# Two-branch layer on eight cores: score unit into the queries, half of the denominators on ACT, another order on POOL

## The chip, the cores and the metric

One Trainium2 chip. The program runs on all 8 cores, each with 512 of the 4096 rows as its own. The time is that of the slowest core in microseconds; less is better.

## What is computed

`x = LN(x0)` of 4096 rows by 256 feeds two branches, and the output is their sum with `x0`. The first is an attention of 16 heads of 16 columns, whose projections and weights are rational:

```python
def _yat_dense(x, w, b, alpha):
    dot = x @ w
    dist = sum(x * x) + sum(w * w) - 2.0 * dot
    return (dot * dot / (dist + EPS) + b) * scale(alpha)
attn = einsum(q, k); sq = attn * attn
nsum = sum(q * q) + sum(k * k)          # per query and head, both of the same row
w = softmax(sq / (nsum - 2.0 * sq + EPS))
out = einsum(w, v) @ wo + bo
```

The second branch is two layers of local attention over windows of 128 rows with rotary factors, each followed by a gated network of 682 hidden columns.

## The kernel before, in words

Three stages follow each other: the projections (0 to some 165 us), the attention with the second branch woven in, and the end. Each engine's instructions are written by hand in one order; semaphores join them.

**Projections** (`*_project`). `UNITS` lists 34 units: for each of 8 groups of 512 rows the products for k and v in two halves of 128 columns, and for the first group, the core's own, q as well. Slot `m` of a loop brings unit `m` in, and older units follow two to four slots behind: PE `dots`, ACT `squares`, DVE `distances` (L421) and inverses, POOL `pairs` (L294) and `quotient` (L302, L311), ACT `finish`. A unit of q or k is then split into three bf16 parts: ACT copies the high part, POOL takes the rest (L321), ACT copies the middle part (L561), POOL takes the low one (L329), and SP stores the parts (L235), 3 blocks for k and 8 for q. DVE's loop also holds the normalising of later row groups, the last after slot 22. For the own rows `norms` sums squares by head on PE, and in `score_units` POOL makes `unit`, the inverse root of `nsum` with a constant in it. `after_project` is the barrier in which every engine waits for all of this.

**Attention** (`*_attend`). 64 rows of tiles (16 heads, 4 tiles of 128 queries), each with 4096 keys, are worked on in 128 half rows of 2048 columns, or 512 pieces of 512. PE multiplies a piece (`scores`, L876) into one of three rotating PSUM banks; ACT squares it into `weights` with `unit` as its scale (`square`, L948). The denominator is `POLE - 1.5 s`, shrunk: POOL forms three quarters of a half row in one operation (`denominators`, L1094) and ACT the last quarter (L955, with a bias from the tile `pole`). The weights need the inverse of every denominator. POOL multiplies them into pairs (L1104), quads (L1109) and octs (L1116); DVE inverts the octs (L1005), multiplies back (L1013, L1023) and forms the weights with a running maximum (L1033); `split_top` (L1045, L1047) hands the row's maximum to PE (L885) and ACT (L958). PE transposes a piece of weights into a rotating bank and subtracts the maximum in it (L891, L895), ACT takes the exponential (L965), PE multiplies with the values (L909). The banks are used in the fixed order of `slot_table`, and each use waits for the engine that emptied the bank three uses ago.

The order is by steps `st`: PE scores piece `st + 20`, transposes piece `st - 12`, and on POOL a table says how many steps ahead of DVE's a half row's four stages stand:

```python
AHEAD = 10, 8, 6, 5
stages = sorted(zip(AHEAD, (denominators, pairs, quads, octs)), key=lambda stage: stage[0])
```

There are 8 tiles for weights, 4 each for pairs and quads and 3 for octs. The second branch (`*_ffn`) is woven into every engine's order by `advance`, so many slots a step; on POOL it is the seam of the transposed input (`f_xT`, L1902, L1909), the factors of the norms (L75 to L90) and the rotations of `f_shared` (L1952 to L1980).

Of the kernel before, what the change touches and what calls it, by code (L numbers as in the profile page):

```python
# [160 lines left out]
OWN_SPLITS = split_units(START[OWN_G])  # L161


def project_tensors(nc, ctx):

    def sb(name, shape, dt=F32):
# [29 lines left out]
    w_squares x_norm xT x_sq dot_sq dist_base y high mid y_sq  # L196
    w_sums_ps x_turned dot x_sums norm_ps sums_taken sums_turned
    sel rstd unit y0 rest0 low filled"""


def sp_project(sp, dram, t, keep, s, xload, fw, fs):
# [54 lines left out]
    for m in sorted(range(NU), key=lambda m: m if UNITS[m][1] == "v" else m + 1.5):  # L256
        if UNITS[m][1] != "v":
            store_parts(split_units(m))
        else:
            store_values(m)  # L260
        if m == START[NG - 2]:
            store_xn(0, T - halo, halo)


def pool_project(pool, const, t, s, keep, tc, a, fw, fs):
# [4 lines left out]
    def head_select():  # L270
# [75 lines left out]
    row_factors(1)  # L346
    set_ffn_constants(pool, fw, fs)
    for m in range(NU + 4):
# [6 lines left out]
        if 3 <= m < NU + 3 and UNITS[m - 3][1] != "v":  # L355
            rest(split_units(m - 3))
        if m >= 4 and UNITS[m - 4][1] != "v":
            low(split_units(m - 4))
# [4 lines left out]
def dve_project(dve, t, keep, s, xload):  # L363
# [97 lines left out]
    for m in range(NU + 2):  # L461
# [18 lines left out]
def act_project(act, t, s):  # L480
# [104 lines left out]
def pe_project(pe, const, t, s):  # L585
# [61 lines left out]
    def norms(k):  # L647
# [3 lines left out]
        if k == 0:  # L651
# [19 lines left out]
    for m in range(NU):  # L671
# [10 lines left out]


def after_project(eng, s):

# [1482 lines left out]
```

## Time and profile before

| what | value |
|---|---|
| time, median of 3 runs | 1274.97 us (1274.77 to 1275.14) |
| profiled execution: span, slowest core | 1271.8 us |
| spans of the 8 cores | 1266.3 to 1271.8 us |
| median of die 0 / die 1 | 1268.5 us, clock 0.958 / 1268.4 us, clock 0.960 |
| instructions | 26960 |

The profiled execution leaves its span, from the first to the last instruction of a core; the runs are timed from outside and are a few us longer. Busy shares are of the span. A chain of waits is followed back from the last instruction, at each step to what released it. In a group of instructions the numbers are the count, busy us, mean ns of one, and the idle time ahead of them with what ended it. POOL is GpSimd, ACT ScalarE, DVE VectorE, PE TensorE, SP the engine that issues the DMAs.

### The profile page before, as it was taken

The page shows a single profiled execution, that of the slowest core. Times are in us where ns is not written, and L with a number is a line of the kernel's source. Part 1 is how long each engine was busy: PE and PEld are TensorE (multiplying, and loading weights), DVE is VectorE, ACT ScalarE, POOL GpSimd, SP SyncE. Part 2 cuts the span into 40 slices and gives each one's busy share as a digit, 9 for nine tenths or more (in the row PEclk, how much of TensorE's full clock was granted, in tenths as well). Part 3 has the DMA queues.
Part 4 walks back from the last instruction along what each step waited for, and adds up shares of the span by engine and source line. Part 5 has one row for each costly group of instructions (what it writes and reads, how often), then busy time and mean ns, then how long its engine had stood idle before and what let it go on. Part 6 is the DMA issues. An engine that isn't in the chain of part 4 may idle for free.

```text
span 1271.8 us, 26960 instructions; the slowest of 8 cores (1266.3 to 1271.8 us)
## 1 busy us (share of the span) xinstructions
PE 1110.2 (87%) x9520; PEld 721.2 (57%) x9520; DVE 1043.1 (82%) x1632; ACT 978.3 (77%) x2051; POOL 1069.6 (84%) x1194
## 2 busy tenths in 40 slices
PE   5677446789999999999898899989899999899888
PEld 4344203456656666666576566556566576566565
DVE  5999927869888988797796898888898897978882
ACT  4688756678887888878787888887788878878753
POOL 5688959998898898987979969899997988989921
PEclk9888858889999999999999999999999999999988
DMA  7565642010102010110112021302010201010002
GB/s 212 170 145 126 161 115 62 1 54 11 53 7 62 7 36 29 31 29 28 42 27 90 7 80 27 109 1 64 5 49 11 59 10 53 7 54 7 1 1 67
DMA packets 88762, 67.17 MB, mean 53 GB/s; under 512 B 54366, under 2 KB 77364, under 8 KB 88628
## 3 DMA queue, kind: packets, MB, share of 16 engines
q1 hardware_dynamic: 88628, 65.45, 18.9%
q8 instruction: 76, 1.25, 0.4%
q14 instruction: 58, 0.48, 0.1%
HBM read 45.89 MB, written 19.53 MB: 51 GB/s over the span
## 4 chain that ended last, share of the span: by engine, by line
PE 51%; ACT 15%; POOL 12%; DVE 10%; issue 9%; SPq 2%; DMA 2%; DVEq 0%; ACTq 0%; POOLq 0%
PE rotating_ps L891 12%; PE out_ps L909 7%; PE rotating_ps L876 6%; PE rotating_ps L895 5%; ACT weights_T L965 5%; PE second_ps L1525 4%; PE second_ps L1395 4%; PE second_ps L1484 3%; ACT weights L948 3%; PE second_ps L1568 2%; ACT f_sim L1657 2%; DVE weights L1033 2%; POOL pair L1104 2%; DVE inverse_ps L1005 2%; POOL weights L1094 1%
## 5 line engine op out<-in xcount | busy, mean ns | idle before, releaser
L965 ACT ACTIVATE weights_T<-rotating_ps 128x512 f32<-128x512 f32 x512 | 313.9, 613 | 143.4 <-PE rotating_ps L895 137.8
L948 ACT ACTIVATE weights<-rotating_ps,score_unit 128x512 f32<-128x512 f32 x512 | 360.7, 710 | 11.0 <-PE rotating_ps L876 11.0
L891 PE MATMUL rotating_ps<-ident,weights 128*128 128x128 f32 x2048 | 323.9, 281 | 25.6 <-ACT weights_T L965 21.0
L1104 POOL TENSOR_TENSOR pair<-weights 128x1024 f32<-128x1024 f32 x128 | 302.6, 2364 | 3.3 <-DVE inverse_ps L1023 1.8
L891 PEld LDWEIGHTS rotating_ps<-ident,weights 128*128 128x128 f32 x2048 | 234.1, 143 | 108.8 <-ACT weights_T L965 38.8
L1005 DVE RECIPROCAL inverse_ps<-oct 128x256 f32<-128x256 f32 x128 | 224.1, 1751 | 51.9 <-POOL oct L1116 51.9
L876 PE MATMUL rotating_ps<-k_stack,q_stack 128*128 128x512 bf16 x512 | 200.3, 395 | 56.6 <-DMA k_stack<-scratch_kstack 29.6
L1033 DVE CUSTOM_DVE_ANT_1 weights<-weights,inverse_ps,row_top 128x1024 f32<-128x1024 f32 x192 | 237.9, 1239 | 2.0
L1094 POOL TENSOR_SCALAR weights<-weights 128x1536 f32<-128x1536 f32 x128 | 188.6, 1474 | 21.2 <-ACT weights L948 10.5
L895 PE MATMUL rotating_ps<-top_row,minus_ones 128*128 128x512 bf16 x512 | 195.7, 382 | 0.0
L1023 DVE TENSOR_TENSOR inverse_ps<-inverse_ps,pair 128x512 f32<-128x512 f32 x256 | 177.7, 694 | 1.7
L1109 POOL TENSOR_TENSOR quad<-pair 128x512 f32<-128x512 f32 x128 | 163.3, 1275 | 7.2
L909 PE MATMUL out_ps<-weights_T,head_values 128*32 128x128 f32 x4096 | 166.2, 280 | 1.1 <-ACT out_T L969 1.1
L909 PEld LDWEIGHTS out_ps<-weights_T,head_values 128*32 128x32 f32 x4096 | 97.0, 109 | 88.8 <-issue 66.1
L876 PEld LDWEIGHTS rotating_ps<-k_stack,q_stack 128*128 128x128 bf16 x512 | 49.9, 98 | 121.4 <-ACT weights_T L965 54.0
L1013 DVE TENSOR_TENSOR inverse_ps<-inverse_ps,quad 128x512 f32<-128x512 f32 x128 | 89.6, 700 | 13.7 <-DVE row_top L1033 0.5
L1116 POOL TENSOR_TENSOR oct<-quad 128x256 f32<-128x256 f32 x128 | 93.3, 729 | 7.8
L955 ACT ACTIVATE weights<-weights,pole 128x512 f32<-128x512 f32 x128 | 94.1, 735 | 0.0
L1395 PE MATMUL second_ps<-f_wqkv,f_xT 128*128 128x512 f32 x148 | 75.2, 632 | 10.0 <-POOL f_xT L1909 6.6
L1033 DVE CUSTOM_DVE_ANT_1 weights<-weights,inverse_ps 128x1024 f32<-128x1024 f32 x64 | 78.0, 1219 | 1.6
L1525 PE MATMUL second_ps<-f_sim,f_w 128*128 128x128 f32 x480 | 67.4, 287 | 1.4 <-ACT f_v L1640 1.3
L1525 PEld LDWEIGHTS second_ps<-f_sim,f_w 128*128 128x128 f32 x480 | 58.2, 184 | 12.1 <-issue 3.6
(226 smaller groups left out, 1739.6 us busy)
## 6 DMA issues: line engine op xcount, KB each, us to landing
k_stack<-scratch_kstack SPq DMA_DIRECT2D x128, 96.0 KB, 2.2
scratch_values<-values SPq DMA_DIRECT2D x16, 512.0 KB, 4.5
head_values<-scratch_values SPq DMA_DIRECT2D x16, 512.0 KB, 3.6
scratch_kstack<-part SPq DMA_DIRECT2D x48, 128.0 KB
x_tiles<-in_x SPq DMA_DIRECT2D x8, 512.0 KB, 8.8
k_stack<-scratch_kstack SPq DMA_DIRECT2D x64, 64.0 KB, 2.2
f_wqkv<-in_wqkv SPq DMA_DIRECT2D x4, 768.0 KB, 7.4
f_w<-in_w SPq DMA_DIRECT2D x4, 682.0 KB
```

Source lines behind the costliest of these rows:

```text
L876: pe.matmul(out[:, :], qst[n % 4][:, :], kst[:, j * G:(j + 1) * G], start=True, stop=True).then_inc(s["filled"], 1)
L891: pe.matmul(out[:, j * P:(j + 1) * P], score_piece(t, 8 * n + g)[:, j * P:(j + 1) * P], const["ident"][:, :], start=(j == 0), stop=False, ...
L895: pe.matmul(out[:, :].rearrange("p (j q) -> p j q", j=4), t["minus"][:, :], t["mrow"][n % 2][:, :].unsqueeze(1).broadcast_to([P, 4, P]), s ...
L909: mm = pe.matmul(ops[j * VW:(j + 1) * VW, 0:P], va[(n // NT) % 2][:, keys, :], pt[m % NPT][:, j * P:(j + 1) * P], start=(g == 0), stop=(g ...
L948: act.activation(score_piece(t, 8 * n + j), bank(("S", 8 * n + j))[:, :], ACT.Square, scale=keep["unit"][:, tile, h:h + 1]).then_inc(s["em ...
L965: act.activation(pt[m % NPT][:, :], bank(("T", m))[:, :], ACT.Exp).then_inc(s["emptied"], 1)
L1005: dve.reciprocal(inv[1][:, 0:Q8], p8[k % NOCT][:, :]).then_inc(s["oct_inv"], 1)
L1023: dve.tensor_tensor(inv[1 - c][:, :], inv[0][:, :], other, ALU.mult).then_inc(s["pair_inv"], 1)
L1033: dve.tensor_tensor_reduce(d, d, inv[1 - c][:, :].unsqueeze(1).broadcast_to([P, 2, Q4]), 0.5 * POLE * SHRINK, top[:, n % 4, at - 1:at] if ...
L1094: pool.tensor_scalar(d[:, 0:HALF - G], d[:, 0:HALF - G], -1.5 * SHRINK, POLE * SHRINK, ALU.mult, ALU.add).then_inc(s["denoms"], 1)
L1104: pool.tensor_tensor(p2[k % NPROD][:, :], d[:, 0:Q2], d[:, Q2:HALF], ALU.mult).then_inc(s["pairs"], 1)
L1525: mm = pe.matmul(out[0:mc, at * P:(at + 1) * P], w1[:, c, part * HID + c0:part * HID + c0 + mc], hT[:, c, :], start=(c == 0), stop=(c == D ...
```

## The change

**The unit goes into the queries.** `finish_q` writes the own queries to a new f32 tile `yat_q` and sums their norms; they are not split there. When `unit` is done, PE transposes it (`units_turn`), DVE copies it (`take_units`), and PE spreads it over each head's 16 rows by a product with a constant (`units_spread`, `head_spread`). In the slots of units 19 and 21, which are v units and have no split, DVE multiplies the queries by it (`scale_q`), and the usual split follows. The squares of the scores then have no scale.

**The denominators.** ACT forms half a half row, two pieces in one operation, with bias and scale as constants of the instruction; POOL forms the other half. The tile `pole` goes.

**POOL's order.** Octs stand 3 steps ahead instead of 5.

```diff
--- before.py
+++ after.py
@@ -146,19 +146,25 @@
     return sum(TG * (g1 - g0) + 2 for g0, g1 in BATCHES[:batch])
 
 
-def split_units(m):
-
-    return sum(u[1] != "v" for u in UNITS[:m])
+Q_SLOTS = [START[4] + 1, START[4] + 3]
+SPLIT_AT = {**{m: u for m, u in enumerate(UNITS) if u[1] == "k"},
+            **{Q_SLOTS[u[2]]: u for u in UNITS if u[1] == "q"}}
+SPLIT_ORDER = sorted(SPLIT_AT)
+SPLITS = len(SPLIT_ORDER)
+
+
+def splits_before(m):
+
+    return sum(at < m for at in SPLIT_ORDER)
 
 
 def parts_stored(k):
 
-    splits = [u[1] for u in UNITS if u[1] != "v"]
-    return 16 * sum(len(STORED[splits[i]]) for i in range(k % 3, k + 1, 3))
-
-
-SPLITS = split_units(NU)
-OWN_SPLITS = split_units(START[OWN_G])
+    return 16 * sum(len(STORED[SPLIT_AT[SPLIT_ORDER[i]][1]]) for i in range(k % 3, k + 1, 3))
+
+
+OWN_NORMS = sum(u[1] != "v" for u in UNITS[:START[OWN_G]])
+UNITS_TURN, UNITS_SPREAD = NORMS_SUMMED + 6, Q_SLOTS[0]
 
 
...
@@ -279,6 +286,17 @@
         pool.affine_select(out=own, in_=own, compare_op=ALU.is_ge, fill=0.0, base=DH - 1,
                            pattern=[[DH, HPC]], channel_multiplier=-1).then_inc(s["sel"], 1)
 
+    def head_spread():
+
+        spread = t["sel_T"][:, :, :]
+        pool.memset(spread, 1.0).then_inc(s["spread_set"], 1)
+        pool.wait_ge(s["spread_set"], 1)
+        pool.affine_select(out=spread, in_=spread, compare_op=ALU.is_ge, fill=0.0, base=0,
+                           pattern=[[P, DC], [1, P]], channel_multiplier=-DH).then_inc(s["spread_set"], 1)
+        pool.wait_ge(s["spread_set"], 2)
+        pool.affine_select(out=spread, in_=spread, compare_op=ALU.is_ge, fill=0.0, base=DH - 1,
+                           pattern=[[-P, DC], [-1, P]], channel_multiplier=DH).then_inc(s["spread_set"], 1)
+
     def row_factors(batch):
 
         tiles, base = slice(*(TG * g for g in BATCHES[batch])), RSQRT_OPS * batch
...
         dve.wait_ge(s["nsum"], OWN_G)
         dve.tensor_scalar(t["nsum"][:, :, :], t["nsum"][:, :, :], EPS, None, ALU.add).then_inc(s["nsum"], 1)
+
+    def take_units():
+
+        dve.wait_ge(s["units_turned"], 1)
+        dve.tensor_copy(t["uT"][:, :], t["norm_ps"][0:H, :]).then_inc(s["units_taken"], 1)
+
+    def scale_q(m):
+
+        k, c = SPLIT_ORDER.index(m), SPLIT_AT[m][2]
+        dve.wait_ge(s["units_spread"], c + 1)
+        dve.wait_ge(s["yq"], c + 1)
+        dve.wait_ge(s["rest0"], k - 1)
+        dve.tensor_tensor(t["y"][:, k % 2, :], t["norm_ps"][:, :], t["yq"][:, c, :], ALU.mult).then_inc(s["yq_scaled"], 1)
 
     row_stats(0, 0)
     scales()
@@ -475,6 +507,10 @@
             take_sums()
         if m == NORMS_SUMMED:
             norm_sums()
+        if m == UNITS_TURN:
+            take_units()
+        if m - 2 in Q_SLOTS:
+            scale_q(m - 2)
 
 
 def act_project(act, t, s):
...
@@ -537,23 +574,44 @@
     def finish(m):
 
         g, n, c = UNITS[m]
-        k, i = split_units(m), "qk".index(n)
-        b = k % 2
+        k = SPLIT_ORDER.index(m)
+        b, done = k % 2, sum(u[1] == "k" for u in UNITS[:m])
         act.wait_ge(s["y0"], m + 1)
         if k >= 2:
             act.wait_ge(s["rest0"], k - 1)
-        if k < 2:
-            act.wait_ge(s["w_sums"], 4)
         act.activation(y[:, b, :], dsq[:, m % ND, :], ACT.Identity, bias=t["bcol"][n][:, c:c + 1],
-                       scale=t["scale"][:, i:i + 1]).then_inc(s["y"], 1)
+                       scale=t["scale"][:, 1:2]).then_inc(s["y"], 1)
+        act.wait_ge(s["y"], done + 1)
+        split_high(k)
+        if g < OWN_G:
+            square_norms(DC + done, y[:, b, :])
+
+    def finish_q(m):
+
+        c = UNITS[m][2]
+        act.wait_ge(s["y0"], m + 1)
+        act.wait_ge(s["w_sums"], 4)
+        act.activation(t["yq"][:, c, :], dsq[:, m % ND, :], ACT.Identity, bias=t["bcol"]["q"][:, c:c + 1],
+                       scale=t["scale"][:, 0:1]).then_inc(s["yq"], 1)
+        act.wait_ge(s["yq"], c + 1)
+        square_norms(c, t["yq"][:, c, :])
+
+    def square_norms(i, src):
+
+        if i >= 2:
+            act.wait_ge(s["norm_ps"], i - 1)
+        act.activation(t["ysq"][:, i % 2, :], src, ACT.Square).then_inc(s["y_sq"], 1)
+
+    def split_high(k):
+
         if k >= 3:
             act.wait_ge(s[f"parts{k % 3}_stored"], parts_stored(k - 3))
-        act.wait_ge(s["y"], k + 1)
-        act.activation(parts[0][:, k % 3, :], y[:, b, :], ACT.Copy).then_inc(s["high"], 1)
-        if k < OWN_SPLITS:
-            if k >= 2:
-                act.wait_ge(s["norm_ps"], k - 1)
-            act.activation(t["ysq"][:, b, :], y[:, b, :], ACT.Square).then_inc(s["y_sq"], 1)
+        act.activation(parts[0][:, k % 3, :], y[:, k % 2, :], ACT.Copy).then_inc(s["high"], 1)
+
+    def finish_scaled_q(m):
+
+        act.wait_ge(s["yq_scaled"], SPLIT_AT[m][2] + 1)
+        split_high(SPLIT_ORDER.index(m))
 
     def split_mid(k):
 
...
+    def units_turn():
+
+        pe.wait_ge(s["unit"], RSQRT_OPS + 1)
+        for j in range(QT):
+            tr = pe.transpose(t["norm_ps"][0:H, j * P:(j + 1) * P], t["unit"][:, j, :], ident[:, :])
+        tr.then_inc(s["units_turned"], 1)
+
+    def units_spread(c):
+
+        if c == 0:
+            pe.wait_ge(s["spread_set"], 3)
+            pe.wait_ge(s["units_taken"], 1)
+        else:
+            pe.wait_ge(s["yq_scaled"], c)
+        pe.matmul(t["norm_ps"][:, :], t["sel_T"][:, c, :], t["uT"][:, :], start=True, stop=True).then_inc(s["units_spread"], 1)
 
     pe.wait_ge(const["ready"], 2)
     weight_norms()
...
 
-AHEAD = 10, 8, 6, 5
+AHEAD = 10, 8, 6, 3
 
 POLE = 1.5 + 5.0 * 2.0 ** -23
 SHRINK = 1.0 / 16
+
+ACT_FROM = 2 * G
 
 
 def piece(m):
...
 
     def square(n, j):
-        h, tile = divmod(n, NT)
-        act.activation(score_piece(t, 8 * n + j), bank(("S", 8 * n + j))[:, :], ACT.Square,
-                       scale=keep["unit"][:, tile, h:h + 1]).then_inc(s["emptied"], 1)
-
-    def denominators(m):
-
-        d = score_piece(t, m)
-        act.wait_ge(s["emptied"], SLOT["S", m] + 1)
-        act.activation(d, d, ACT.Identity, bias=t["pole"][:, :], scale=-1.5 * SHRINK).then_inc(s["last_denoms"], 1)
+        act.activation(score_piece(t, 8 * n + j), bank(("S", 8 * n + j))[:, :], ACT.Square).then_inc(s["emptied"], 1)
+
+    def denominators(k):
+
+        d = half_row(t, k)[:, ACT_FROM:HALF]
+        act.wait_ge(s["emptied"], SLOT["S", 4 * k + 3] + 1)
+        act.activation(d, d, ACT.Copy, bias=POLE * SHRINK, scale=-1.5 * SHRINK).then_inc(s["last_denoms"], 1)
 
     def copy_row(n):
         act.activation(t["mrow"][n % 2][:, :], bank(("M", n))[:, 0:P], ACT.Copy).then_inc(s["emptied"], 1)
...
     def denominators(k):
 
         d = half_row(t, k)
-        pool.wait_ge(s["emptied"], SLOT["S", 4 * k + 2] + 1)
-        pool.tensor_scalar(d[:, 0:HALF - G], d[:, 0:HALF - G], -1.5 * SHRINK, POLE * SHRINK, ALU.mult,
+        pool.wait_ge(s["emptied"], SLOT["S", 4 * k + ACT_FROM // G - 1] + 1)
+        pool.tensor_scalar(d[:, 0:ACT_FROM], d[:, 0:ACT_FROM], -1.5 * SHRINK, POLE * SHRINK, ALU.mult,
                            ALU.add).then_inc(s["denoms"], 1)
 
     def pairs(k):
```

POOL in the projections, from slot 22 on (`dist_pairs` opens a slot; `values` and `dot_sq` are quotients, `split_rest` and the last `part` the two halves of a split). Before:

```order
L294 TENSOR_TENSOR dist_pairs<-dist 128x256
L302 TENSOR_TENSOR dot_sq<-dot_sq,dist_inv 128x512
L329 TENSOR_TENSOR part<-split_rest,part 128x512
L294 TENSOR_TENSOR dist_pairs<-dist 128x256
L311 TENSOR_TENSOR values<-dot_sq,dist_inv 128x16x16 x2
L321 TENSOR_TENSOR split_rest<-yat,part 128x512
L294 TENSOR_TENSOR dist_pairs<-dist 128x256
L302 TENSOR_TENSOR dot_sq<-dot_sq,dist_inv 128x512
L329 TENSOR_TENSOR part<-split_rest,part 128x512
```

With the change:

```order
L312 TENSOR_TENSOR dist_pairs<-dist 128x256
L320 TENSOR_TENSOR dot_sq<-dot_sq,dist_inv 128x512
L339 TENSOR_TENSOR split_rest<-yat,part 128x512
L347 TENSOR_TENSOR part<-split_rest,part 128x512
L312 TENSOR_TENSOR dist_pairs<-dist 128x256
L329 TENSOR_TENSOR values<-dot_sq,dist_inv 128x16x16 x2
L339 TENSOR_TENSOR split_rest<-yat,part 128x512
L347 TENSOR_TENSOR part<-split_rest,part 128x512
L312 TENSOR_TENSOR dist_pairs<-dist 128x256
L320 TENSOR_TENSOR dot_sq<-dot_sq,dist_inv 128x512
L339 TENSOR_TENSOR split_rest<-yat,part 128x512
L347 TENSOR_TENSOR part<-split_rest,part 128x512
```

Each slot now has a rest and a low part, where before they took turns: the splits of q lie between those of k.

POOL in the start of the attention, behind the rotations of the first window. Before:

```order
L1104 TENSOR_TENSOR pair<-weights 128x1024
L1109 TENSOR_TENSOR quad<-pair 128x512
L1094 TENSOR_SCALAR weights<-weights 128x1536
L1116 TENSOR_TENSOR oct<-quad 128x256
L1104 TENSOR_TENSOR pair<-weights 128x1024
L1919 TENSOR_TENSOR f_rope<-f_rope_in,f_qk_scales 128x256
L1109 TENSOR_TENSOR quad<-pair 128x512
L1094 TENSOR_SCALAR weights<-weights 128x1536
L1909 COPY f_xT<-f_xT 128x1
```

With the change:

```order
L1185 TENSOR_TENSOR pair<-weights 128x1024
L1197 TENSOR_TENSOR oct<-quad 128x256
L1190 TENSOR_TENSOR quad<-pair 128x512
L1175 TENSOR_SCALAR weights<-weights 128x1024
L1185 TENSOR_TENSOR pair<-weights 128x1024
L1197 TENSOR_TENSOR oct<-quad 128x256
L2000 TENSOR_TENSOR f_rope<-f_rope_in,f_qk_scales 128x256
L1190 TENSOR_TENSOR quad<-pair 128x512
L1175 TENSOR_SCALAR weights<-weights 128x1024
L1990 COPY f_xT<-f_xT 128x1
```

The oct stands behind the pair of the next half row instead of ahead of it, and between pair and quad.

## Rows read from the trace of the kernel before

**Rows 1.** Page, part 1: busy us (share of the span) xinstructions.
```profile
PE 1110.2 (87%) x9520; PEld 721.2 (57%) x9520; DVE 1043.1 (82%) x1632; ACT 978.3 (77%) x2051; POOL 1069.6 (84%) x1194
```
**Rows 2.** Chain of waits by line: 174 to 235, 400 to 800, 800 to 1000 us.
```profile
by line: POOL pair L1104 22.7%; POOL weights L1094 16.9%; POOL quad L1109 12.4%; POOL oct L1116 8.3%; issue 7.7%; DMA k_stack<-scratch_kstack 6.1%; ACT weights L948 4.0%; PE rotating_ps L891 3.4%; PE rotating_ps L876 2.5%; ACT weights L955 
...
by line: PE rotating_ps L891 18.3%; PE out_ps L909 10.3%; PE rotating_ps L876 8.4%; PE rotating_ps L895 7.6%; ACT weights_T L965 7.2%; PE second_ps L1525 7.0%; PE second_ps L1395 5.0%; issue 4.2%; ACT weights L948 4.1%; PE second_ps L1568 3
...
by line: issue 11.3%; PE rotating_ps L891 9.7%; PE out_ps L909 5.5%; PE rotating_ps L876 5.0%; PE rotating_ps L895 4.0%; PE second_ps L1395 3.9%; PE second_ps L1484 3.6%; ACT weights_T L965 3.5%; POOL pair L1104 3.5%; POOL weights L1094 2.9
```
**Rows 3.** Busy time in two stretches, core 5; columns as its head names them.
```profile
240.00:300.00 60.00, 53.56 (x497) 33.89 (x497) 46.58 (x68) 47.51 (x104) 57.00 (x56) 0.94 0.11 30
400.00:500.00 100.00, 95.91 (x878) 62.82 (x876) 86.10 (x137) 83.40 (x178) 86.68 (x102) 1.00 0.12 37
```
**Rows 4.** Timeline of POOL, projections: start us, duration us, line, operation, wait ahead.
```profile
122.62 0.73 POOL L294 TENSOR_TENSOR dist_pairs<-dist 128x256 f32<-128x256 f32 x1 [1.15 <-DVE dist L421]
...
162.63 1.15 POOL L329 TENSOR_TENSOR part<-split_rest,part 128x512 bf16<-128x512 f32 x1 [0.74 <-ACT part L561]
```
**Rows 5.** Groups of instructions by line, and one row of SP's timeline.
```profile
L329 POOL TENSOR_TENSOR part<-split_rest,part 128x512 bf16<-128x512 f32 x18 | 20.9, 1163 | 0.7 <-ACT part L561 0.7
L561 ACT ACTIVATE part<-split_rest 128x512 bf16<-128x512 f32 x18 | 11.3, 629 | 22.7 <-POOL split_rest L321 22.1
...
48.46 12.07 SPq L235 DMA_DIRECT2D scratch_qstack<-part  x16
```
**Rows 6.** Groups of instructions, shapes apart: prices for POOL and ACT.
```profile
L1094 POOL TENSOR_SCALAR weights<-weights 128x1536 f32<-128x1536 f32 x128 | 188.6, 1474 | 21.2 <-ACT weights L948 10.5
...
L88 POOL TENSOR_SCALAR f_rtmp<-f_rtmp 128x16 f32<-128x16 f32 x33 | 6.7, 204 | 2.9
...
L518 ACT ACTIVATE dot_sq<-dot_ps,yat_scale 128x512 f32<-128x512 f32 x16 | 10.8, 674 | 1.8 <-PE dot_ps L627 1.8
L520 ACT ACTIVATE dot_sq<-dot_ps 128x512 f32<-128x512 f32 x18 | 10.5, 581 | 3.6 <-PE dot_ps L631 3.6
L507 ACT ACTIVATE xsq_T<-xn_T 128x1024 f32<-128x1024 f32 x8 | 8.5, 1058 | 0.3
```
**Rows 7.** Timeline of POOL in the start of the attention.
```profile
179.65 1.27 POOL L1109 TENSOR_TENSOR quad<-pair 128x512 f32<-128x512 f32 x1
181.00 1.47 POOL L1094 TENSOR_SCALAR weights<-weights 128x1536 f32<-128x1536 f32 x1
182.55 0.73 POOL L1116 TENSOR_TENSOR oct<-quad 128x256 f32<-128x256 f32 x1
183.24 2.34 POOL L1104 TENSOR_TENSOR pair<-weights 128x1024 f32<-128x1024 f32 x1
```
**Rows 8.** Waits of PE, 174 to 300: us in total, times, longest.
```profile
PE second_ps L1395 <- POOL f_xT L1909: 6.6, 1, 6.6
...
PE second_ps L1421 <- POOL f_shared L1963: 2.5, 1, 2.5
```
**Rows 9.** Timeline of PE and DVE at 833 us.
```profile
833.26 0.63 PE L1421 MATMUL second_ps<-ident,f_shared 128*128 128x128 f32 x4 [1.45 <-POOL f_shared L1980]
...
833.83 1.76 DVE L1005 RECIPROCAL inverse_ps<-oct 128x256 f32<-128x256 f32 x1 [3.54 <-POOL oct L1116]
```
**Rows 10.** Chain of waits, pieces: first and last of the 23 and the 60.
```profile
245.51 0.72 ACT weights L955
...
1196.70 0.52 ACT weights L955
...
243.82 0.57 ACT weights L948
...
1198.77 0.04 ACT weights L948
```
**Rows 11.** Timeline of POOL and DVE at 438 us.
```profile
438.46 0.72 POOL L1116 TENSOR_TENSOR oct<-quad 128x256 f32<-128x256 f32 x1
...
439.42 1.75 DVE L1005 RECIPROCAL inverse_ps<-oct 128x256 f32<-128x256 f32 x1
```

More of the change, by code:

```diff
@@ L195 @@
     stats normed half_alpha power w_sums den pairs pair_inv inv nsum
-    w_squares x_norm xT x_sq dot_sq dist_base y high mid y_sq
-    w_sums_ps x_turned dot x_sums norm_ps sums_taken sums_turned
-    sel rstd unit y0 rest0 low filled"""
+    w_squares x_norm xT x_sq dot_sq dist_base y yq_scaled high mid y_sq
+    w_sums_ps x_turned dot x_sums norm_ps sums_taken sums_turned units_turned units_taken units_spread
+    sel spread_set rstd unit yq y0 rest0 low filled"""
 def sp_project(sp, dram, t, keep, s, xload, fw, fs):
@@ L230, in store_parts @@
     def store_parts(k):
-        g, n, c = [u for u in UNITS if u[1] != "v"][k]
+        g, n, c = SPLIT_AT[SPLIT_ORDER[k]]
         for blk, part in enumerate(STORED[n]):
@@ L254, in sp_project @@
     store_xn(halo, 0, QT)
[L256 to L259, printed above, removed]
+    for m in range(NU + 2):
+        if m < NU and UNITS[m][1] == "v":
             store_values(m)
-        if m == START[NG - 2]:
+        if m - 1 in SPLIT_AT:
+            store_parts(SPLIT_ORDER.index(m - 1))
+        if m == START[NG - 2] + 1:
             store_xn(0, T - halo, halo)
@@ L331, in score_units @@
     def score_units():
-        unit, nsum, ntmp = (a.rearrange("p t h -> p (t h)") for a in (keep["unit"][:, :, :], t["nsum"][:, :, :], t["ntmp"][:, :, :]))
+        unit, nsum, ntmp = (t[n][:, :, :].rearrange("p t h -> p (t h)") for n in ("unit", "nsum", "ntmp"))
         pool.wait_ge(s["nsum"], OWN_G + 1)
@@ L346, in pool_project @@
     row_factors(1)
+    head_spread()
     set_ffn_constants(pool, fw, fs)
@@ L354, in pool_project @@
             quotient(m - 2)
[L355 to L358, printed above, removed]
+        if m - 3 in SPLIT_AT:
+            rest(SPLIT_ORDER.index(m - 3))
+        if m - 4 in SPLIT_AT:
+            low(SPLIT_ORDER.index(m - 4))
         if m == NORMS_SUMMED + 4:
@@ L441, in take_sums @@
     def take_sums():
-        dve.wait_ge(s["norm_ps"], OWN_SPLITS)
+        dve.wait_ge(s["norm_ps"], OWN_NORMS)
         dve.tensor_copy(t["nT"][:, :], t["norm_ps"][0:H, :]).then_inc(s["sums_taken"], 1)
@@ L514, in squares @@
             act.wait_ge(s["y0"], m - ND + 1)
-            act.wait_ge(s["y"], split_units(m - ND + 1))
+            act.wait_ge(s["y"], sum(u[1] == "k" for u in UNITS[:m - ND + 1]))
+            act.wait_ge(s["yq"], sum(u[1] == "q" for u in UNITS[:m - ND + 1]))
         if n == "v":
@@ L572, in act_project @@
             squares(m + 1)
-        if 3 <= m < NU + 3 and UNITS[m - 3][1] != "v":
+        if 3 <= m < NU + 3 and UNITS[m - 3][1] == "q":
+            finish_q(m - 3)
+        if 3 <= m < NU + 3 and UNITS[m - 3][1] == "k":
             finish(m - 3)
-        if m >= 4 and UNITS[m - 4][1] != "v":
-            split_mid(split_units(m - 4))
+        if m - 3 in Q_SLOTS:
+            finish_scaled_q(m - 3)
+        if m - 4 in SPLIT_AT:
+            split_mid(SPLIT_ORDER.index(m - 4))
         if m in START and UNITS[m][0] + 1 < NG:
@@ L654, in norms @@
         pe.matmul(t["norm_ps"][0:H, :], t["sel"][:, (1 - c) * HPC:(1 - c) * HPC + H], t["ysq"][:, k % 2, :],
-                  start=(k == 0), stop=(k == OWN_SPLITS - 1)).then_inc(s["norm_ps"], 1)
+                  start=(k == 0), stop=(k == OWN_NORMS - 1)).then_inc(s["norm_ps"], 1)
     def sums_turn():
@@ L678, in pe_project @@
         if 4 <= m < START[OWN_G] + 4 and UNITS[m - 4][1] != "v":
-            norms(split_units(m - 4))
+            norms(sum(u[1] != "v" for u in UNITS[:m - 4]))
         if m == NORMS_SUMMED:
             sums_turn()
+        if m == UNITS_TURN:
+            units_turn()
+        if m in Q_SLOTS:
+            units_spread(Q_SLOTS.index(m))
 def after_project(eng, s):
-    eng.wait_ge(s["norm_ps"], OWN_SPLITS)
+    eng.wait_ge(s["norm_ps"], OWN_NORMS)
     eng.wait_ge(s["mid"], SPLITS)
@@ L689, in after_project @@
     eng.wait_ge(s["nsum"], OWN_G + 1)
-    eng.wait_ge(s["unit"], RSQRT_OPS + 1)
+    eng.wait_ge(s["yq_scaled"], DC)
     eng.wait_ge(s["xn_stored"], 32)
@@ L987, in act_attend @@
         if piece(st + SCORES - 1) and (st + SCORES) % 4 == 0:
-            denominators(st + SCORES - 1)
+            denominators((st + SCORES) // 4 - 1)
         if piece(st - FOLD) and (st - FOLD) % 8 == 0:
```

9 lines of the change are left out of this document (4 added, 5 removed).

## The prediction

> **What bounds the kernel now.** I read the page first, for the busy shares of the engines [rows 1]. PE is busy 87% of the span, POOL 84%, DVE 82% and ACT 77%: four engines within ten points, so a mean cannot name the bound. The span is 1271.8 us, 3.2 under the median of 1274.97; I sum against the span and add these 3.2 back unchanged.
>
> Next I asked for the chain of waits by stretch [rows 2]. From 174 to 235 us, where the attention fills its buffers, four lines of POOL hold 60% of it. From 400 to 800 no line of POOL or DVE is among the first ten: it is PE, with ACT in between, because the two hand three rotating banks to each other. From 800 to 1000 POOL is back, beside "issue" and PE. Busy time by stretch agrees [rows 3]: in 240 to 300 POOL has 57.0 of 60 us, more than PE; in 400 to 500 PE has 95.9 of 100 and POOL 86.7. So a faster POOL can pay in the start (174 to 265) and around 800 to 1000, and the rest of the attention follows PE and its banks. The end of the projections is a stage of its own: from 122.62 to the last low part at 162.63 POOL hardly waits [rows 4].
>
> **The change part by part.** *Projections.* The queries are kept as f32 and split at slots 19 and 21 of 34, where before they were split first. Per split that is one subtraction for the rest and one for the low part, 1.16 us each [rows 5]: 4 x 1.16 = 4.64 us of POOL leave the first 60 us and enter POOL's order at about 118 to 130 (the order shown above). Early they gain next to nothing, since DVE's statistics set the pace there. Late, POOL waits once more, 1.15 us for a distance that DVE delivers after the last normalising, and then not again until the last split [rows 4]. DVE's first new multiplication is of the size of its other passes over a 512-column bank and comes ahead of that distance; I let it shift it by 0.6 us. So 4.64 - 1.15 + 0.6 = 4.1 us. The bounds: 0, should the early subtractions give back as much as the late ones cost; 6.6, if ACT's four late copies (4 x 0.63, rows 5) add to POOL instead of lying beside it. The stores of the two query splits move too: 16 of them took 12.07 us of SP's queue [rows 5]. SP so spends 6 us per query split inside some 16 us of lengthened slots, and catches up in the eight slots behind: 0. Were that cover gone, a later split would wait for its buffer, some us. The turn of the units, two small products on PE and a copy on DVE lie in PE's gaps: 0. Three constants on POOL stand ahead of a wait for a DMA: 0.
>
> *Denominators on POOL.* Now 1474 ns for 1536 columns; the same operation takes 204 ns for 16 [rows 6]. The line through both gives 1.05 us for 1024 columns, proportion 0.98; the saving is 0.43 to 0.49, taken 0.45. The order also hides waits. In [rows 7] denominators and oct start 0.07 to 0.08 us after the end of what stands ahead, while the pair, whose input is older, starts 0.04 before the oct's end. With pair, oct, quad, denominators two more of the joints no longer follow their own input: about 0.11 per half row. Together 0.56 us a half row.
>
> *The start.* POOL forms 11 of its 128 denominators from 174 to 265 us. 11 x 0.56 = 6.2 us, less 0.3 because the first pair waits for ACT's longer operation. PE has room for it: it waits 6.6 us for f_xT and 2.5 for f_shared, both written by POOL [rows 8]. I take -5.8; bounds -3.2 (only the seven of POOL's denominators that the 16.9% of rows 2 hold, at 0.45) and -6.2.
>
> *800 to 1000.* The 2.9% of rows 2 are four denominators of POOL: 4 x 0.56 = 2.2. PE waits 1.45 us there for POOL's rotation, and DVE 3.54 for an oct [rows 9]. The late oct takes a little back: -2.0. Bounds -7 (half of the some 25 half rows of the stretch at 0.56) and +4 (the late oct, below).
>
> *ACT.* A scale from SBUF costs 93 ns: 674 against 581 ns for the same square from PSUM [rows 6]. So 512 squares save 47.6 us. The denominators go from about 0.72 us to that of a 1024-column operation with constants, 1058 ns [rows 6, 10]: +0.34, 128 times, 43.5 us, and the engine is left as full as it was.
> The Trainium skill (ScalarE: Activation LUTs, What ACT_TABLE_LOAD costs) gives 186 ns and 0.833 ns a column with constants, 1039 for 1024; the 6.1 us below would be 0.3 smaller by it.
> What counts is the chain from 240 to 1200. It holds 23 pieces of the denominators, 13.2 us, or 18 whole ones, which lengthen by 18 x 0.34 = 6.1, and 60 pieces of squares, 32.4 us, or about 46 whole ones of 0.7, which save 46 x 0.093 = 4.3 [rows 10]. So +1.8, taken +2.2, since one long operation ahead of an exponential holds a bank longer than four short ones. Bounds -5 and +8.
>
> The sum: 4.1 - 5.8 - 2.0 + 2.2 = **-1.5 us**: 1270.3 against the traced span, **1273.5 us** against the median. What a measurement here can tell from no change is about 0.2%, 2.5 us.
>
> **The rivals.**
> *1, POOL's relief carries further.* For: where POOL has worked off a window of the second branch, DVE's reciprocal starts 0.2 us after the oct's end [rows 11]; with 0.56 us a half row POOL comes back sooner. Against: from 400 to 800 the chain never passes POOL. If the stretch of 800 to 1000 gives its bound and ACT's two changes cancel: 4.1 - 6.2 - 7 + 0 = -9, so 1266; with nearly all of it 1267.
> *2, slower: the late oct starves DVE.* Before, oct k was behind the next denominators; now it is behind the next pair as well, whose duration is 2.34 us [rows 7], and POOL earns that back only after 2.34 / 0.56 = 4.2 half rows. Where POOL has just waited for DVE's statistics it has two half rows behind it, and the oct comes 1.2 us later; at rows 11 that is straight on DVE. It decides where the top parts of a row reach PE with under 1.2 us in hand. At five of the ten windows: 1273.5 + 6 = 1279.5. Against: after the start the list of waits has none of PE for top parts.
> *3, PE is the bound throughout.* Then POOL's relief gives nothing and 4.1 + 2.2 = 6.3 stay: 1281.3. Against: rows 8, waits of PE for POOL.
> [...]
> *4, the constants do not shorten the squares.* Then 6.1 and more come from ACT instead of 2.2: 1279.
>
> **How the numbers follow.** The forecast 41%, own range 1270 to 1277; rival 1 32%; rival 2 17%; rivals 3 and 4 5% each. Faster by over 0.2% (below 1272.4) is rival 1 and a quarter of the forecast: 0.42. Slower (above 1277.5) is rivals 2, 3 and most of 4: 0.26. Within it 0.32. The range takes in rival 1 with its bound, and 2 and 4: 1266 to 1281.
>
> **What would show it.** POOL's denominators at 0.98 to 1.05 us; ACT's squares 93 ns shorter and its denominators near 1058 ns; the last low part at about 166.7 instead of 162.63; PE's waits for f_xT and f_shared under 4 us together; from 400 to 800 the same time for the same half rows within 2 us. The prediction is wrong if that stretch moves by more than 4 us, if DVE's waits for octs in the attention grow by more than 10 us, or if the projections end at their old time.

## The result and the profile after

The changed kernel takes **1290.52 us** (median of 4 runs, 1288.91 to 1291.74) against 1275.06 for the kernel before in the same series: ratio 1.0098, 95% interval 1.0059 to 1.0138. So it is slower, by 15.5 us in the medians, and outside the range of 1266 to 1281. The two medians divided give 1.0121, inside the interval; why the stated ratio is lower is open, so the loss is known as 12.5 to 15.5 us. Every ratio here leaves out three slow executions of the later series (1387 to 1394 us, one die at a granted clock of 0.79 to 0.82). The traced execution has a span of 1289.7 us against 1271.8, 17.9 more; the sums below go by these two. The traced core is the slowest of eight in each, and the cores of the changed kernel lie further apart (1282.7 to 1289.7), so places in time are good to a few us only.

The page of the changed kernel, busy time and share by engine, answers to [rows 1]:

```profile
span 1289.7 us, 26996 instructions; the slowest of 8 cores (1282.7 to 1289.7 us)
PE 1116.0 (87%) x9528; PEld 722.9 (56%) x9528; DVE 1041.7 (81%) x1635; ACT 974.8 (76%) x2051; POOL 1011.9 (78%) x1196
```

POOL works 57.7 us less, as intended, and the span did not shrink by any of it. The groups of the same page (busy us, mean ns | idle us just before, and what ended it) say what happened to the single operations:

```profile
L1185 POOL TENSOR_TENSOR pair<-weights 128x1024 f32<-128x1024 f32 x128 | 302.6, 2364 | 52.7 <-DVE inverse_ps L1104 38.4
L1030 ACT ACTIVATE weights<-rotating_ps 128x512 f32<-128x512 f32 x512 | 312.7, 618 | 14.9 <-PE rotating_ps L959 14.8
L1086 DVE RECIPROCAL inverse_ps<-oct 128x256 f32<-128x256 f32 x128 | 224.2, 1751 | 78.8 <-POOL oct L1197 78.7
L1190 POOL TENSOR_TENSOR quad<-pair 128x512 f32<-128x512 f32 x128 | 163.2, 1275 | 0.1
L1175 POOL TENSOR_SCALAR weights<-weights 128x1024 f32<-128x1024 f32 x128 | 133.9, 1046 | 23.6 <-ACT weights L1030 12.9
L1036 ACT ACTIVATE weights<-weights 128x1024 f32<-128x1024 f32 x128 | 136.8, 1069 | 0.0
L1197 POOL TENSOR_TENSOR oct<-quad 128x256 f32<-128x256 f32 x128 | 93.4, 730 | 0.0
```

The prices came as foreseen: POOL's denominators 1046 ns, ACT's squares 618, ACT's denominators 1069. The joints ahead of quad and oct are gone (0.1 and 0.0 us, against 7.2 and 7.8 in the groups of before). But two waits grew. POOL's pairs stand idle 52.7 us (3.3 before), 38.4 of it until DVE has read an old pair buffer. DVE's reciprocal stands idle 78.8 us until an oct (51.9 before); 5.9 of this growth is the wait for the very first oct, 32.1 us against 26.3, and belongs to the late start shown below. The two groups before:

```profile
L1104 POOL TENSOR_TENSOR pair<-weights 128x1024 f32<-128x1024 f32 x128 | 302.6, 2364 | 3.3 <-DVE inverse_ps L1023 1.8
L1005 DVE RECIPROCAL inverse_ps<-oct 128x256 f32<-128x256 f32 x128 | 224.1, 1751 | 51.9 <-POOL oct L1116 51.9
```

The waits of PE by line (us in total, times, longest) show what of this reaches PE:

```profile
PE rotating_ps L959 <- ACT weights_T L1046: 28.5, 64, 2.7
PE rotating_ps L968 <- DVE top_parts L1128: 18.8, 5, 5.2
```

and the same two before:

```profile
PE rotating_ps L876 <- ACT weights_T L965: 22.2, 35, 2.5
PE rotating_ps L885 <- DVE top_parts L1047: 5.9, 2, 4.6
```

So PE waits 12.9 us longer for DVE's top parts, and 6.3 us longer for a bank that ACT empties. That is 19.2 us of growth. Of the 17.9 us by which the span grew, 8.05 lie before the first score (below), so 9.9 are left for the attention; PE's waits for POOL's f_xT and f_shared, which shrank from 13.1 to 6.5 us in all, pay for part of the difference.

One place shows the whole chain. POOL's timeline of the changed kernel (start, duration), beside the window of [rows 3]:

```profile
262.63 1.27 POOL L1190 TENSOR_TENSOR quad<-pair 128x512 f32<-128x512 f32 x1
263.99 1.04 POOL L1175 TENSOR_SCALAR weights<-weights 128x1024 f32<-128x1024 f32 x1
265.12 0.73 POOL L2054 TENSOR_TENSOR f_shared<-f_shared,f_rope 128x256 f32<-128x256 f32 x1
265.81 0.73 POOL L2055 TENSOR_TENSOR f_shared<-f_shared,f_rope 128x256 f32<-128x256 f32 x1
266.49 1.27 POOL L2044 TENSOR_TENSOR f_shared<-f_shared 128x512 f32<-128x512 f32 x1
267.72 1.27 POOL L2058 TENSOR_TENSOR f_shared<-f_shared,f_rope 128x512 f32<-128x512 f32 x1
269.07 1.26 POOL L2061 TENSOR_TENSOR f_shared<-f_shared 128x512 f32<-128x512 f32 x1
270.29 2.37 POOL L1185 TENSOR_TENSOR pair<-weights 128x1024 f32<-128x1024 f32 x1
272.61 0.73 POOL L1197 TENSOR_TENSOR oct<-quad 128x256 f32<-128x256 f32 x1
```

and the same work in the kernel before:

```profile
258.52 1.29 POOL L1109 TENSOR_TENSOR quad<-pair 128x512 f32<-128x512 f32 x1
259.90 1.47 POOL L1094 TENSOR_SCALAR weights<-weights 128x1536 f32<-128x1536 f32 x1
261.45 0.73 POOL L1973 TENSOR_TENSOR f_shared<-f_shared,f_rope 128x256 f32<-128x256 f32 x1
262.14 0.72 POOL L1974 TENSOR_TENSOR f_shared<-f_shared,f_rope 128x256 f32<-128x256 f32 x1
262.82 0.72 POOL L1116 TENSOR_TENSOR oct<-quad 128x256 f32<-128x256 f32 x1
```

From the quad's end to the oct's start it was 262.82 - 259.81 = 3.0 us; it is now 272.61 - 263.90 = 8.7. Not the pair alone (2.4 us) came in between: the oct also moved two steps down in the program, past the work of the second branch that stands there, here three operations of some 1.27 us each. Downstream, DVE and then PE in the changed kernel:

```profile
273.38 1.76 DVE L1086 RECIPROCAL inverse_ps<-oct 128x256 f32<-128x256 f32 x1 [5.54 <-POOL oct L1197]
277.16 0.22 DVE L1128 TENSOR_SCALAR top_parts<-top_parts,row_top 128x1 bf16<-128x1 bf16 x1
277.52 0.27 PE L968 MATMUL rotating_ps<-identity_bf,top_parts 128*128 128x128 bf16 x1 [5.17 <-DVE top_parts L1128]
```

DVE idles 5.54 us until the oct, makes the row's top out of it, and PE idles 5.17 us until the top. At 927.36 (DVE, 5.55 for an oct) and 931.50 (PE, 4.26 for top parts) the same happens again. At 838.52 DVE waits 5.24 us for an oct, and at 851.86 PE waits 2.36 us for top parts.

The granted clock of TensorE shows a second cost of these waits. From 925 to 930 us it is 1.00 (2.4 GHz); in the next two stretches of 5 us, behind PE's wait of 4.26 us, it is 0.58 and 0.74, mixtures of that level and the lower one of 1.2 GHz; from 940 it is 1.00 again. From 850 to 860 it is 0.73 and 0.59. Neither the kernel before nor the changed kernel with the old order has a dip at these two places. From 275 to 285 it is 0.54 and 0.77, but there the kernel before dips as well (0.50 and 0.91, from 265 to 275). An estimate from these clocks: each of the two new dips takes at most 3.4 us of PE's work at full clock. No run separates this from the waits.

The projections are the other new place. POOL's last low part starts at 167.43 instead of 162.63 [rows 4], 4.8 us later; but the first score starts at 179.53 instead of 171.48, 8.05 later. SyncE's queue in the changed kernel, stores of the parts alone (line 242), with the two groups of query stores and then the last two of the key stores:

```profile
122.28 7.79 SPq L242 DMA_DIRECT2D scratch_qstack<-part  x8
130.75 5.08 SPq L242 DMA_DIRECT2D scratch_kstack<-part  x3
135.88 5.50 SPq L242 DMA_DIRECT2D scratch_qstack<-part  x8
...
164.04 4.33 SPq L242 DMA_DIRECT2D scratch_kstack<-part  x3
169.04 4.29 SPq L242 DMA_DIRECT2D scratch_kstack<-part  x3
```

and the last ones of the kernel before:

```profile
156.41 3.61 SPq L235 DMA_DIRECT2D scratch_kstack<-part  x3
161.21 3.97 SPq L235 DMA_DIRECT2D scratch_kstack<-part  x3
```

A row of several stores runs from the first one's start to the last one's end, so it can hold a pause: the first eight query stores are three of 0.6 us, then nothing from 124.19 to 126.88, then five more. From 126.88 on the queue issues without a gap over 0.15 us. It ends at 173.33, 4.75 us after the last low part's end (167.43 + 1.15), where it used to end at 165.18, 1.40 after it. The 3.35 us of difference and the 4.8 of POOL make 8.15, against 8.05 seen at the first score. More stores are not all of it: in this full queue the first of three key stores takes 2.6 to 4.0 us. Before, from 110 us on, most took 1.2 to 1.4 (two took 2.5 and 2.7); only behind its own query stores, from 61 to 75 us, did it take 3.8, 2.5 and 3.4. Why is open.

### The profile page after: what moved, and what is told of

Its sections match the earlier page's. It is cut to its first block, busy times and chain, and to the rows that moved or that the text cites. A ratio compares the mean times of both kernels' runs of the same rounds, so it can differ in the third digit from the quotient of the medians.

```text
span 1289.7 us, 26996 instructions; the slowest of 8 cores (1282.7 to 1289.7 us)
## 1 busy us (share of the span) xinstructions
PE 1116.0 (87%) x9528; PEld 722.9 (56%) x9528; DVE 1041.7 (81%) x1635; ACT 974.8 (76%) x2051; POOL 1011.9 (78%) x1196
## 4 chain that ended last, share of the span: by engine, by line
PE 44%; POOL 18%; ACT 17%; issue 10%; DVE 8%; DMA 1%; SPq 1%; ACTq 0%; POOLq 0%; DVEq 0%
PE rotating_ps L974 10%; PE out_ps L992 6%; ACT weights_T L1046 6%; PE rotating_ps L959 4%; PE rotating_ps L978 4%; POOL pair L1185 4%; PE second_ps L1606 3%; PE second_ps L1476 3%; PE second_ps L1565 3%; ACT weights L1036 3%; ACT weights L1030 3%; PE second_ps L1649 2%; ACT f_sim L1738 2%; PE second_ps L1542 2%; POOL values L329 1%
## 5 line engine op out<-in xcount | busy, mean ns | idle before, releaser
L1185 POOL TENSOR_TENSOR pair<-weights 128x1024 f32<-128x1024 f32 x128 | 302.6, 2364 | 52.7 <-DVE inverse_ps L1104 38.4
L1030 ACT ACTIVATE weights<-rotating_ps 128x512 f32<-128x512 f32 x512 | 312.7, 618 | 14.9 <-PE rotating_ps L959 14.8
L1086 DVE RECIPROCAL inverse_ps<-oct 128x256 f32<-128x256 f32 x128 | 224.2, 1751 | 78.8 <-POOL oct L1197 78.7
L1175 POOL TENSOR_SCALAR weights<-weights 128x1024 f32<-128x1024 f32 x128 | 133.9, 1046 | 23.6 <-ACT weights L1030 12.9
L1036 ACT ACTIVATE weights<-weights 128x1024 f32<-128x1024 f32 x128 | 136.8, 1069 | 0.0
```

Source lines behind the costliest of these rows:

```text
L1030: act.activation(score_piece(t, 8 * n + j), bank(("S", 8 * n + j))[:, :], ACT.Square).then_inc(s["emptied"], 1)
L1036: act.activation(d, d, ACT.Copy, bias=POLE * SHRINK, scale=-1.5 * SHRINK).then_inc(s["last_denoms"], 1)
L1086: dve.reciprocal(inv[1][:, 0:Q8], p8[k % NOCT][:, :]).then_inc(s["oct_inv"], 1)
L1185: pool.tensor_tensor(p2[k % NPROD][:, :], d[:, 0:Q2], d[:, Q2:HALF], ALU.mult).then_inc(s["pairs"], 1)
```

## The experiments

Theories: **O**, the late oct starves DVE and through it PE. **A**, ACT's one long denominator operation holds up the pairs and the banks. **P**, the late end of the projections costs what lies before the first score. The four kernels below ran on one chip beside runs of the kernel before (median 1276.02 there; their ratios are to these). Those of the changed kernel have its line numbers, those of the kernel before its own.

**The changed kernel with the old order.**

```diff
-AHEAD = 10, 8, 6, 3
+AHEAD = 10, 8, 6, 5
```

> The changed kernel with the old order of POOL's stages (AHEAD 10, 8, 6, 5: the oct goes ahead of the next half row's pair again). The change took 15.5 us more in the median; about 8 of them lie before the first score. Theory O, the late oct: the order costs what the attention lost, so this run gives back 6 to 9 us (1282 to 1285), pairs wait under 10 us for DVE's pair_inv (52.7 us idle in the changed kernel) and DVE's reciprocal is idle some 52 us instead of 78.8. Theory A, ACT's one long denominator operation: the pairs and the banks wait for it whatever the order, so the time stays within 3 us of 1290.5.

Measured: 1275.55 us, ratio 1.0002 (0.9992 to 1.0011). The order alone takes back everything, more than O had asked for; A alone is out. By ratios, 1.0098 against 1.0002, the order costs the changed kernel 0.96%, some 12 us; by the medians, each against its own runs of the kernel before, 15.9; and 17.7 by the spans (1289.7 and 1272.0). DVE's reciprocal is idle 47.9 us, and PE's waits for top parts are at their old size:

```profile
PE rotating_ps L959 <- ACT weights_T L1046: 23.0, 48, 2.7
PE rotating_ps L968 <- DVE top_parts L1128: 5.2, 2, 3.9
```

The pairs still stand idle 17.6 us, not the under 10 expected, 11.9 of it until DVE. So the order is not the only cause of that wait.

**The kernel before with the new order alone.**

```diff
-AHEAD = 10, 8, 6, 5
+AHEAD = 10, 8, 6, 3
```

> The kernel before with the new order alone (AHEAD 10, 8, 6, 3), POOL's denominators still 1474 ns. Theory O: slower by 5 us or more (1280 or above), with DVE's reciprocal idle over 70 us. Theory A: within 2 us of 1275.

Measured: 1293.57 us, ratio 1.0139 (1.0126 to 1.0153). That is +17.5 us, with POOL's long denominators, old projections and old ACT: O holds without any other part of the change. The groups and waits of this kernel:

```profile
L1104 POOL TENSOR_TENSOR pair<-weights 128x1024 f32<-128x1024 f32 x128 | 302.6, 2364 | 23.0 <-DVE inverse_ps L1023 15.4 <-ACT weights L955 0.7
L1005 DVE RECIPROCAL inverse_ps<-oct 128x256 f32<-128x256 f32 x128 | 224.2, 1752 | 89.0 <-POOL oct L1116 88.9
PE rotating_ps L885 <- DVE top_parts L1047: 20.8, 5, 5.4
```

DVE idles 37.1 us more for octs than before (89.0 against 51.9; 2.3 of it for the first oct), and PE's waits for top parts grow by 14.9 us (20.8 against 5.9). Of the five waits the two largest lie where they do in the changed kernel:

```profile
270.99 0.27 PE L885 MATMUL rotating_ps<-identity_bf,top_parts 128*128 128x128 bf16 x1 [5.39 <-DVE top_parts L1047]
928.06 0.22 PE L885 MATMUL rotating_ps<-identity_bf,top_parts 128*128 128x128 bf16 x1 [5.05 <-DVE top_parts L1047]
```

**The kernel before with the denominators halved alone.**

```diff
-    def denominators(m):
+    def denominators(k):
 
-        d = score_piece(t, m)
-        act.wait_ge(s["emptied"], SLOT["S", m] + 1)
-        act.activation(d, d, ACT.Identity, bias=t["pole"][:, :], scale=-1.5 * SHRINK).then_inc(s["last_denoms"], 1)
+        d = half_row(t, k)[:, 2 * G:HALF]
+        act.wait_ge(s["emptied"], SLOT["S", 4 * k + 3] + 1)
+        act.activation(d, d, ACT.Copy, bias=POLE * SHRINK, scale=-1.5 * SHRINK).then_inc(s["last_denoms"], 1)
...
-            denominators(st + SCORES - 1)
+            denominators((st + SCORES) // 4 - 1)
...
-        pool.wait_ge(s["emptied"], SLOT["S", 4 * k + 2] + 1)
-        pool.tensor_scalar(d[:, 0:HALF - G], d[:, 0:HALF - G], -1.5 * SHRINK, POLE * SHRINK, ALU.mult,
+        pool.wait_ge(s["emptied"], SLOT["S", 4 * k + 1] + 1)
+        pool.tensor_scalar(d[:, 0:2 * G], d[:, 0:2 * G], -1.5 * SHRINK, POLE * SHRINK, ALU.mult,
```

> The kernel before with the denominators halved alone (ACT forms 1024 columns in one operation with constants, POOL 1024), squares with their scale, old order, old projections. By the prediction's own terms: start -5, 800 to 1000 -2, ACT 18 x 0.34 = +6, so 1272 to 1275. Theory A: 1280 or more, with PE's waits for banks emptied by ACT grown by over 6 us.

Measured: 1281.41 us, ratio 1.0043 (1.003 to 1.0057): +5.4 us, where the prediction's own terms had 1272 to 1275. A's forecast is met here, so the halving has a price beside that of the order. ACT's busy time grows from 978.3 to 1017.1 us. PE's waits for a bank that ACT should empty:

```profile
PE rotating_ps L876 <- ACT weights_T L965: 32.5, 61, 2.8
```

against 22.2 us in 35 waits before, +10.3. And the pairs stand idle 25.9 us, 18.7 of it until DVE, in the old order: that is the rest left open by the first run. A POOL that has less to do runs ahead until its four pair buffers are full; this wait by itself is slack and no loss. It is also not where most of POOL's time goes here: its waits for DVE's statistics (`f_ln_mv` and `f_ssq`) grow from 58.0 to 94.9 us, the waits for pair buffers by 16.9.

**The changed kernel with the old order and ACT's quarter of the denominators.** What remains of the change is the unit in the queries, the squares without scale, and constants in place of the bias tile in ACT's quarter.

```diff
-AHEAD = 10, 8, 6, 3
+AHEAD = 10, 8, 6, 5
...
-ACT_FROM = 2 * G
+ACT_FROM = 3 * G
```

> The changed kernel with the old order and the old share of ACT in the denominators (a quarter, with constants): what stays of the change is the unit multiplied into the queries and the squares without scale. Theory P: the projections still end about 8 us late and the squares give back some 4, so 1276 to 1281. If ACT's long operation is what costs (theory A), this is at least 5 us under the run with the old order alone; by theory O it is within 3 us of it.

Measured: 1267.74 us, ratio 0.9935 (0.9923 to 0.9947). It beats both kernels, by 8.3 us the one before. It is also 7.8 us under the kernel that differs by the halving alone (1275.55), so A's price shows with the new projections too. The expectation of 1276 to 1281 missed: it took the squares for 4 us, and what this kernel takes off ACT is worth far more. Part of that is not the squares: the denominators of a quarter are 94 ns shorter too (735 to 641), 12.0 us in all beside the squares' 49.9. ACT's groups of this kernel:

```profile
L1030 ACT ACTIVATE weights<-rotating_ps 128x512 f32<-128x512 f32 x512 | 310.8, 613 | 14.3 <-PE rotating_ps L959 14.1
L1036 ACT ACTIVATE weights<-weights 128x512 f32<-128x512 f32 x128 | 82.1, 641 | 0.0
```

and of the kernel before:

```profile
L948 ACT ACTIVATE weights<-rotating_ps,score_unit 128x512 f32<-128x512 f32 x512 | 360.7, 710 | 11.0 <-PE rotating_ps L876 11.0
L955 ACT ACTIVATE weights<-weights,pole 128x512 f32<-128x512 f32 x128 | 94.1, 735 | 0.0
```

**The steps set apart.** POOL's second-branch line 75 marks the same ten places in every kernel. Its row gives the start of the first and of the last, to a tenth of a us; here are the rows of the six kernels, in the order of the table below:

```profile
L75 POOL TENSOR_SCALAR f_ln_rstd<-f_ln_mv x10: 190/190/190, 319.1 to 1220.0; 128x1 int32<-128x1 int32 x10
L75 POOL TENSOR_SCALAR f_ln_rstd<-f_ln_mv x10: 190/190/192, 325.6 to 1238.5; 128x1 int32<-128x1 int32 x10
L75 POOL TENSOR_SCALAR f_ln_rstd<-f_ln_mv x10: 191/192/193, 320.7 to 1220.2; 128x1 int32<-128x1 int32 x10
L75 POOL TENSOR_SCALAR f_ln_rstd<-f_ln_mv x10: 192/192/193, 320.9 to 1240.0; 128x1 int32<-128x1 int32 x10
L75 POOL TENSOR_SCALAR f_ln_rstd<-f_ln_mv x10: 192/192/193, 314.7 to 1226.3; 128x1 int32<-128x1 int32 x10
L75 POOL TENSOR_SCALAR f_ln_rstd<-f_ln_mv x10: 192/192/193, 322.3 to 1212.2; 128x1 int32<-128x1 int32 x10
```

With the first score of each trace this cuts the span into four:

| kernel | first score | to the first mark | to the last mark | to the end | span |
|---|---|---|---|---|---|
| before | 171.5 | 147.6 | 900.9 | 51.8 | 1271.8 |
| changed | 179.5 | 146.1 | 912.9 | 51.2 | 1289.7 |
| changed, old order | 178.7 | 142.0 | 899.5 | 51.8 | 1272.0 |
| before, new order | 170.2 | 150.7 | 919.1 | 51.1 | 1291.1 |
| before, halves | 171.2 | 143.5 | 911.6 | 53.1 | 1279.4 |
| changed, old order, quarter | 177.6 | 144.7 | 889.9 | 52.6 | 1264.8 |

Each row is one execution and its slowest core, so differences of 2 us mean little; those of 10 do. In the long middle the order costs 18.2 us (from before) or 13.4 (from the changed kernel), the halving 10.7 or 9.6, and what the last kernel takes off ACT (squares without scale, constants in the quarter) gives 11.0.

## Why the prediction was wrong

**The step that failed is the late oct.** The prediction called it rival 2: "the late oct starves DVE", priced at 1.2 us at five of ten windows, 6 us, with 17% of the chance; in the sum it "takes a little back". Measured alone it is +17.5 us. The mechanism was the one named, from the oct over DVE and the top parts to PE. The size, the chance and the places were not: at the forecast's place [rows 11] DVE waits 0.64 us in the changed kernel (at 450.56) and PE not at all for top parts, and the new waits of PE stand where POOL works off rotations.

- *The delay.* It was counted as "the next pair as well, whose duration is 2.34 us". The trace of the change shows 5.7 us in the place read above (8.7 against 3.0), since the oct also went past the second branch's work in two steps of POOL's program. The 1.2 us of the rival are that pair less two half rows of savings, and nothing for this work.
- *The earning back.* "POOL earns that back only after 4.2 half rows" supposes that POOL's saved time brings the oct forward. It doesn't where POOL is behind by a whole group of rotations, and elsewhere the saved time ends in POOL's own waits, for pair buffers (38.4 us in the changed kernel, 1.8 before) and for DVE's statistics (93.9 against 58.0).
- *The evidence against.* "After the start the list of waits has none of PE for top parts" said only that the waits were zero, not how much was in hand. With the octs late, waits of 2.4 to 5.4 us appeared at about 271 to 278, 848 to 852 and 928 to 932. The lower clock behind the last two had no term at all.

The sum by its other steps lies near what was measured with the old order back: forecast -1.5 us, measured -0.5 against the kernel before in the same series. That is luck, as errors of several us cancel:

- *Projections, +4.1.* The last low part came 4.8 us later, at 167.43, where 166.7 had been named. The term missed SyncE: "catches up in the eight slots behind: 0" was wrong, the queue had no pause from 126.88 us to its end and added some 3.3. Together 8.05 at the first score, 7.2 and 6.1 in the two kernels with the old order.
- *The start, -5.8.* The number came, in part by luck: 147.6 to 142.0 us from the first score to the first mark, -5.6, with the old order. But the term was POOL's relief alone, with the joints that only the new order saves (and with 11 denominators, where the stretch holds 12). The halving alone gives -4.1, or -2.7 beside the kernel with the quarter; that kernel, in which POOL's denominators are as long as before, has -2.9. With the new order it is -1.5; that stretch is where the order first takes its price. PE's waits for POOL did not fall under 4 us as named: 3.4 and 1.6 us for f_xT and 1.0 for f_shared stay of the 9.1 [rows 8].
- *800 to 1000, -2.0.* Under the new order the sign was the other: from 810.49 and 962.57 us to 822.33 and 979.83 for the same two marks of POOL, +5.4. With the old order the term holds: 813.62 and 962.86, -2.8.
- *ACT, +2.2.* Both of its parts were too small, by some 4 and 5 us, with opposite signs. "46 x 0.093 = 4.3" for the squares: the kernel with the quarter gained 11.0 in the middle, and its shorter denominators are only 18 x 0.094 = 1.7 of that in the same terms. "18 x 0.34 = 6.1" for the denominators: 10.7 and 9.6. Durations were right, so the count of pieces was too low: a chain gives each moment to one engine, and ACT's time can also lie ahead of pieces that it gives to PE or to issue. That reading is argued, not shown. PE's 10.3 us of longer waits for banks fit it for the denominators; for the squares PE's two bank waits shrink by 4.0 us only (22.2 to 19.9, 21.0 to 19.3), and where the other 7 lie is open.
- *400 to 800 "the same time within 2 us".* One piece of the chain, 24 products of the second branch, starts at 691.82 before and at 703.40 after, +11.6, and the first mark was 6.5 late. So +5.1 between them; with the old order it is +0.8, so the order did it. Among the tests named, this one and "DVE's waits for octs" that grow by more than 10 us (26.9, 21.0 without the first) fell, as the text said a wrong prediction would show.

Rival 1, relief that carries further, did not happen in the changed kernel. Rival 3, PE as the bound throughout, gives no account of it either: PE's busy time hardly moves (1110.2 and 1116.0 us), its waits do. The Trainium skill (Perfetto Trace Analysis, Identifying the Most-Contended Engine) would optimize the engine of highest occupancy first, and it judges TensorE by its weight loads and not by matmul busy time. By that measure PE stands at 57% [rows 1] and POOL, at 84%, comes first. The run with the quarter disagrees here: it relieves ACT, the least busy of the other three at 77%, to 923.2 us, and is 8.3 us faster with POOL as busy as before. No run here relieves POOL without loading ACT, so what that alone would give is not shown. Rival 4 is out: squares went from 710 to 618 ns.

What stays open. That SyncE's stores cost the 3.3 us is read from the traces; splitting the queries two slots earlier, to give the queue more cover, was not tried. So theory P is read from the first scores and tested by no run of its own. An oct still earlier than in the old order (AHEAD 10, 8, 6, 6), ACT's half as two short operations, and more pair buffers were not tried either. So whether A's price is that of one long operation, or of ACT's total work, is not told apart.

## What to carry to other kernels

- The last of a chain of stages feeds another engine. Put it late and its delay is everything that stands in the program between the old place and the new, not the one operation that it swaps with; and the other engine pays where it has little in hand. Here an order that saved 15 us of joints on POOL (7.2 and 7.8) cost 17.5.
- Time saved on one engine is not a gain until somebody downstream was waiting for it. POOL's 58 us came back as its own waits, for pair buffers and for DVE's statistics (some 36 us more for each, in a span that is longer), while the 55 us taken from ACT, whose work stands between PE's products, gave 8 in spite of a start 6 us later.
- When a change has several parts, time each alone. Three parts of +17.5, +5.4 and -8.3 us sum to +14.6, and the whole measured +15.5; seen as one it looked like a bad idea, and it holds one that is faster than both kernels.

## What the runs showed of the hardware

- An ACT operation with constants for scale and bias is shorter: the 512-column square takes 711 ns with its scale from SBUF (the kernel with the halves alone) and 613 without (the one with the quarter), the in-place denominators over 1024 columns 1069 ns. The Trainium skill (ScalarE: Activation LUTs, What ACT_TABLE_LOAD costs) gives 186 ns and 0.833 ns a column, 1039 for 1024 as an estimate. The trace is 30 ns above it.
- The same is seen for a bias: the in-place denominators over 512 columns take 735 ns with their bias from SBUF, as an Identity, and 641 with a constant, as a Copy.
- The time that SyncE takes to issue a store is not a constant. The 16 query stores take 0.57 to 0.75 us each in the changed kernel. The first key store behind a store of values takes 2.6 to 4.0 us while the queue has no pauses (3.8, 2.5 and 3.4 in the kernel before, from 61 to 75 us), and the two behind it 0.6 each; in the pauses of the kernel before, from 78 us on, most such first stores take 1.2 to 1.4.
- The granted clock of TensorE fell behind a short wait: after 4.26 us of waiting at 931.50 it is 0.58 and 0.74 in the stretches 930 to 935 and 935 to 940, between stretches at 1.00.
